# Scores of two 64-wide heads: the third part of the product over 64 rows, both heads issued side by side

**Profiler page.** The page is one execution under the profiler, slowest core; times in us unless marked ns, Lnnn a source line. Parts: engine busy times, 40 slices in busy tenths (PEclk is TensorE's granted clock), DMA queues, the critical chain, the costliest instruction groups (busy, mean ns, idle before and its releaser), DMA issues.

```text
span 2314.7 us, 31110 instructions
## 1 busy us (share of the span) xinstructions
PE 1923.7 (83%) x10159; PEld 1101.8 (48%) x10159; DVE 1392.9 (60%) x3031; ACT 1225.2 (53%) x1822; POOL 201.5 (9%) x209
## 2 busy tenths in 40 slices
PE   6999999947499999999469999849928999934893
PEld 2555555536355555555222222238814555534773
DVE  3777777651667776667584442143476666676665
ACT  3555565513365566655349999723335555533451
POOL 0000000013000000000000000044400000003432
PEclk9999999968799999999779999959959999966997
DMA  9300000021100000000100000032110000020311
GB/s 227 2 1 1 1 0 0 1 93 50 55 13 22 21 21 12 18 21 19 28 1 1 1 0 1 1 118 71 48 35 8 13 20 10 19 93 21 88 42 52
DMA packets 87173, 72.19 MB, mean 31 GB/s; under 512 B 29184, under 2 KB 76048, under 8 KB 86800
## 3 DMA queue, kind: packets, MB, share of 16 engines
q1 hardware_dynamic: 80912, 57.94, 10.1%
q0 software_dynamic: 6144, 12.76, 1.7%
HBM read 47.81 MB, written 22.67 MB: 30 GB/s over the span
## 4 chain that ended last, share of the span: by engine, by line
PE 60%; issue 13%; DVE 13%; POOL 6%; ACT 5%; DMA 2%; SPq 0%; ACTq 0%; DVEq 0%; POOLq 0%
PE ot L1233 10%; PE s L1216 6%; PE s L773 5%; PE ot L784 5%; PE s L1218 5%; PE ot L3022 5%; PE s L3047 4%; PE mm L741 4%; POOL f_rows L2197 3%; POOL sp_outs L2204 3%; PE mm L1256 2%; ACT probs L3100 2%; DVE stats L310 1%; PE mm L761 1%; PE mm L796 1%
## 5 line engine op out<-in xcount | busy, mean ns | idle before, releaser
L1335 ACT ACTIVATE probs<-s,zeros 128x1024 f32<-128x1024 f32 (+4 forms) x384 | 343.7, 918 | 304.6 <-PE s L1218 192.1
L1412 DVE TENSOR_TENSOR big_c<-big_c,probs 128x1024 f32<-128x1024 f32 (+4 forms) x288 | 249.8, 896 | 82.1 <-ACT probs L1335 80.6
L1233 PE MATMUL ot<-probs,big_c 128*64 128x512 f32 (+3 forms) x1280 | 296.6, 576 | 0.0
L3100 ACT ACTIVATE probs<-s,zeros 128x1024 f32<-128x1024 f32 x256 | 267.0, 1112 | 34.4 <-PE s L3047 32.7
L1216 PE MATMUL s<-a1d_q_rows,a1d_k_high 128*128 128x512 f32 (+3 forms) x384 | 157.9, 412 | 8.2 <-DVE a1d_x_lo L1023 8.2
L773 PE MATMUL s<-q_ch,k_ch 128*128 128x512 f32 (+3 forms) x384 | 154.9, 503 | 0.0
L878 ACT ACTIVATE probs<-s,zeros,half 128x1024 f32<-128x1024 f32 (+7 forms) x128 | 106.6, 833 | 88.5 <-PE s L773 79.4
L3047 PE MATMUL s<-q_ch,k_ch 64*128 64x512 bf16 x512 | 142.4, 386 | 9.0 <-ACT probs L3100 7.1
L784 PE MATMUL ot<-probs 128*128 128x512 f32 (+3 forms) x384 | 148.6, 496 | 0.1
L1218 PE MATMUL s<-a1d_q_rows,a1d_k_low 128*128 128x512 f32 (+3 forms) x384 | 143.1, 373 | 0.0
L3022 PE MATMUL ot<-probs,wide_w 128*32 128x512 f32 x1024 | 137.4, 610 | 1.1 <-ACT probs L3100 0.4
(11 more groups left out here) (366 smaller groups left out, 3580.6 us busy)
## 6 DMA issues: line engine op xcount, KB each, us to landing
out_w<-rec_dram SPq DMA_DIRECT2D x48, 256.0 KB, 3.8
f_w_raw<-in_f_w SPq DMA_DIRECT2D x16, 512.0 KB, 6.9
f_rows<-zero_row SPq DMA_DIRECT2D x4, 1518.0 KB, 15.8
f_rows_in<-f_rows SPq DMA_DIRECT2D x12, 396.0 KB, 4.7
f_raw<-in_f_w SPq DMA_DIRECT2D x8, 514.0 KB, 7.8
f_rows_in<-f_rows SPq DMA_DIRECT2D x8, 330.0 KB, 5.8
nrm<-sp_outs SPq DMA_DIRECT2D x4, 512.0 KB, 5.1
nrm_ch<-sp_outs SPq DMA_DIRECT2D x4, 512.0 KB, 4.7
```

The costliest lines, as they stand in the source:

```text
L1233: ins = nc.tensor.matmul(ot[h * DK:(h + 1) * DK, a:z], v[:, b, k, 0 if shared else h, :], probs[:, (2 * k + h) % RING, a:z], start=(k == 0 ...
L1335: nc.scalar.activation(probs[:, i % RING, low:T], s[h][:, low:T], ACT.Exp, bias=zeros[:], scale=scale).then_inc(exp_done.sem, 1)
L1412: nc.vector.tensor_tensor(part, part, probs[:, i % RING, low_of(k):T], ALU.add).then_inc(summed.sem, 1)
L3100: nc.scalar.activation(probs[:, (k % 2) * G2 + h, :], s[i % 2][:], ACT.Exp, bias=zeros[:], scale=D2 ** -0.5).then_inc(exp_done.sem, 1)
```

**Old kernel.**

- median of 3 runs: 2317.22 us (2316.61 to 2318.05)
- profiled execution: 2316.57 us, its span 2314.7 us
- busy over the span: PE 1923.7 us (83%), VectorE 1392.9 us (60%), ScalarE 1225.2 us (53%)
- chain that ended last: PE 60%, issue 13%, VectorE 13%, GpSimd 6%, ScalarE 5%
- second product of the scores, L1218: 384 + 256 matmuls, 143.1 + 101.3 us as recorded
- exponentials of the two layers, L1335: 384 instructions, 343.7 us

**Reference program.**

```python
# second attention, 16 heads
allowed = (i < n//2) & (j < n//2) | (i >= n//2) & (j <= i)
q = (x @ Wq + bq); k = (x @ Wk + bk); v = (x @ Wv + bv)      # per head: n x 64
scores = where(allowed, einsum('bhqd,bhkd->bhqk', q / sqrt(64), k), -inf)
out = einsum('bhqk,bhkd->bhqd', softmax(scores), v) @ Wo

# fourth attention, 8 heads, k and v of width 64 shared by all heads, no mask
sim = einsum('bhid,bjd->bhij', q * 64 ** -0.5, k)
out = einsum('bhij,bjd->bhid', softmax(sim), v) @ Wo
```

**Patch.** The score of a step is issued for both heads together: first the products with `k_over` of head 0, those of head 1 (in the second attention with the mask's product behind them), all over 128 rows, and then, for each chunk of at most 512 queries, the product with `k_under` of head 0 over rows 0 to 63 and that of head 1 over rows 64 to 127, one behind the other. q low x k low is no longer computed in the fourth attention. The signals of both heads come at the end of these. The wait for the exponential of the step before is now ahead of each head's first product. Pieces and output projections go behind the product with v of their step, and so do the copies that take them up.

```diff
--- before.py
+++ after.py
@@ -1058,8 +1058,8 @@
 
             pieces = [("q", 0), ("q", 1)] + ([] if shared else [("k", 0), ("k", 1), ("v", 0), ("v", 1)])
             NP, NQ = len(pieces), sum(x != "v" for x, _ in pieces)
-            slots = {0: 0, 8: 1} if shared else {0: 0, 2: 1, 4: 2, 7: 3, 10: 4, 13: 5}
-            INVERT_AT, SCALE_AT, OUT_AT, ADD_AT = 5, 10, (12, 15), (13, 15)
+            slots = {0: 0, 4: 1} if shared else {0: 0, 1: 1, 2: 2, 3: 3, 5: 4, 6: 5}
+            INVERT_AT, SCALE_AT, OUT_AT, ADD_AT = 5, 10, (6, 7), (13, 15)
             first_banks = [m(0), m(1)] if shared else [x[:, c * CH:(c + 1) * CH] for x in (s0, s1, ot) for c in range(2)]
 
             stage_loaded = going_on("direct_stage_loaded", PAIRS, 16)
@@ -1205,21 +1205,25 @@
                         ins = nc.tensor.matmul(bank, w_lo[:, w], x_hi[:, cols], start=False, stop=True)
                     ins.then_inc(projected.sem, 1)
 
-                def score(turn, b, k, h):
-                    u, i = 2 * b + h, b * STEPS + 2 * k + h
-                    if k == 0 and h == 0:
+                def score(turn, b, k):
+
+                    if k == 0:
                         pe.wait_ge(stacked.sem, stacked.here(turn, (b + 1) * NQ))
-                    wait(pe, exp_done, turn, i - 1)
-                    dst, keys = s[h], slice(k * P, (k + 1) * P)
+                    keys = slice(k * P, (k + 1) * P)
+                    for h in range(2):
+                        u = 2 * b + h
+                        wait(pe, exp_done, turn, b * STEPS + 2 * k + h - 1)
+                        for a, z in chunks(low_of(k), T):
+                            nc.tensor.matmul(s[h][:, a:z], k_over[u][:, keys], q_rows[:, u, a:z], start=True, stop=False)
+                            if masked and k >= HALF and a == low_of(k):
+                                nc.tensor.matmul(s[h][:, a:a + P], ident_b, mask_kq, start=False, stop=False)
                     for a, z in chunks(low_of(k), T):
-                        own = masked and k >= HALF and a == low_of(k)
-                        nc.tensor.matmul(dst[:, a:z], k_over[u][:, keys], q_rows[:, u, a:z],
-                                         start=True, stop=False)
-                        ins = nc.tensor.matmul(dst[:, a:z], k_under[u][:, keys], q_rows[:, u, a:z],
-                                               start=False, stop=not own)
-                        if own:
-                            ins = nc.tensor.matmul(dst[:, a:a + P], ident_b, mask_kq, start=False, stop=True)
-                    ins.then_inc(scored.sem, 1)
+                        for h in range(2):
+                            u, rows = 2 * b + h, slice(h * DK, (h + 1) * DK)
+                            ins = nc.tensor.matmul(s[h][:, a:z], k_under[u][rows, keys], q_rows[rows, u, a:z],
+                                                   start=False, stop=True)
+                            if z == T:
+                                ins.then_inc(scored.sem, 1)
 
                 def product(turn, b, k):
 
@@ -1262,18 +1266,16 @@
                         alone = first and b == 0
                         earlier = unit_before(turn, b)
                         for k in range(TB):
-                            for h in range(2):
-                                i = 2 * k + h
-                                score(turn, b, k, h)
-                                if h and k:
-                                    product(turn, b, k - 1)
-                                elif h and not alone:
-                                    product(*earlier, TB - 1)
-                                    sum_keys(*earlier)
-                                if i in slots and not (last and b):
-                                    piece(*group_at(turn, b), slots[i])
-                                if i in OUT_AT and not alone:
-                                    out_quad(*earlier, OUT_AT.index(i))
+                            score(turn, b, k)
+                            if k:
+                                product(turn, b, k - 1)
+                            elif not alone:
+                                product(*earlier, TB - 1)
+                                sum_keys(*earlier)
+                            if k in slots and not (last and b):
+                                piece(*group_at(turn, b), slots[k])
+                            if k in OUT_AT and not alone:
+                                out_quad(*earlier, OUT_AT.index(k))
                     if last:
                         product(turn, 1, TB - 1)
                         sum_keys(turn, 1)
@@ -1338,8 +1340,8 @@
                                     copy_out(*earlier)
                                 if i == 2 and not alone:
                                     copy_rows(*earlier)
-                                if i in slots and not (last and b):
-                                    copy_piece(*group_at(turn, b), slots[i])
+                                if h and k in slots and not (last and b):
+                                    copy_piece(*group_at(turn, b), slots[k])
                     if last:
                         copy_out(turn, 1)
                         copy_rows(turn, 1)
@@ -1439,8 +1441,8 @@
                             for h in range(2):
                                 i = 2 * k + h
                                 add_up(turn, b, k, h)
-                                if i in slots and not (last and b):
-                                    take_rest(*group_at(turn, b), slots[i])
+                                if h and k in slots and not (last and b):
+                                    take_rest(*group_at(turn, b), slots[k])
                                 if i == INVERT_AT and not alone:
                                     invert(*earlier)
                                 if i == SCALE_AT and not alone:
```

**Forecast.** The prediction took TensorE to bound both attention stretches. Shared slots save 69 us, shape changes cost 33 us and waits 6 us, leaving 30 us of gain: 2287 us, range 2262 to 2312.

**Outcome.** The kernel now needs 1.3% less time.

The changed kernel takes 2287.85 us (median of 4 runs, 2287.05 to 2289.26), the one before 2317.64 us in the same comparison. The ratio is 0.9874, 95% interval 0.9862 to 0.9886. That is 29.8 us less.

What follows compares the result with a forecast made beforehand.

Steps and rivals of the forecast that it cites:

- the two heads' matmuls side by side, less the changes of shape: Second and fourth attention, products with low k: 69 us saved by shared slots, 33 us lost to shape changes, 36 us remain.
- order and place: Steps of both attentions: the tighter order, with exponentials beginning only after the whole score, adds 6 us of waits.
- TensorE bounds both layers, so what leaves it there shortens the kernel: Second and fourth attention: TensorE is busy 336.7 of 350 us and 189.9 of 190 us, so saved work is saved time.
- The halves run at once, a pair takes one slot of 0.23 us: Products with low k: two heads share each slot, saving 29 us in the fourth attention and 40 us in the second.
- A change of the array's shape costs 0.17 us: Every step gets a third shape change, to half the rows, at 0.17 us: 33 us over 64 + 128 steps.
- Slots less changes stay as gain, 36 us: Both attentions: of 69 us of shared slots, 33 us goes to shape changes and 36 us remain.
- The tighter order costs 6 us of waits: Both exponentials begin only after the whole score; bare steps hardly wait, short masked ones have less slack: 6 us taken off.

**Why the prediction was right in its total and not in two of its terms.**

The forecast was 2287 us, the measured time is 2287.85, against 2317.6 before. The total is made of other parts than the forecast had, so its closeness is luck. In what follows a slot is the distance between the starts of two matmuls of 512 columns, 0.23 us; the shape is the rows and columns of the array that a matmul uses; and a bare step is one of 128 keys with no projection or output product in it:

| part | forecast | measured | how |
|---|---|---|---|
| the two heads' matmuls side by side, less the changes of shape | -36 us | -17.2 us | new order over 128 rows 2305.04, with the halves 2287.85 |
| order and place | +6 us | -12.9 us | 2317.93 beside 2305.04 |

**TensorE bounds both layers, so what leaves it there shortens the kernel.** Right in the main for the fourth attention. In the second it was right on average only: TensorE was busy for 337 of 350 us, and yet stood before projections and output products until VectorE had their input or bank ready, in short waits at fixed places of each batch.

**The halves run at once, a pair takes one slot of 0.23 us.** Right. Four matmuls over 64 rows take 0.66 us, and 1.14 us when both heads are put on the same half; that kernel takes 2335.0 us, 47 us more.

**A change of the array's shape costs 0.17 us.** Nearly right, a little too low. The forecast took it from the slow first matmul behind the product with v. With two changes more in each step of the fourth attention, and in those of the second that have two chunks of queries, the kernel took 2326.0 us; in the fourth every one cost 0.20 to 0.21 us, so that 192 steps pay 38 us and not 33.

**Slots less changes stay as gain, 36 us.** This step failed. With 0.20 us for a change 31 us of TensorE's work go, but 17.2 us of time. In the fourth attention 13.4 us of 16.6 arrive (64 steps at 0.46 less 0.20 us); in the bare steps the second head's first product now waits about 0.1 us for ScalarE's exponential, and such a step takes 3.75 us where the forecast had 3.6 (3.91 before). In the second attention 4.0 us of about 14 arrive (an estimate of 40 us of slots by columns, less 0.20 us in 128 steps). The waits for VectorE ahead of the projections took 9 of the missing 10: from the new order over 128 rows to the halves those of q and k grew from 3.0 to 10.9 us and that of v from 11.0 to 12.3 us. That these waits take the gain is borne out by a run with the last projection of v one step later, where the wait of v is gone and those of q and k are still there: the halves then give 6.9 us in the second attention.

**The tighter order costs 6 us of waits.** This step failed in its sign. The forecast looked at the exponentials alone, whose cost is there (first products of both heads ahead of the second ones: 3.0 to 3.5 us), and not at the projections and output products, which the change moves too. Behind the product with v instead of between the scores of the two heads they gave 15.9 us: with this place and that of the copies that go with it changed, and the scores as before, the kernel took 2301.5 against 2317.4 us.

The main cause of the measured 29.8 us has two parts: 17.2 us from the two heads' 64-row matmuls sharing slots, net of what the changes of shape (0.20 us in each of 192 steps) and the new waits take, and 15.9 us from putting the projections and output products behind the product with v, where they wait less for VectorE, less 3.5 us that the joined order of the scores costs. The forecast's two errors, 19 us each way, cancelled by luck.

**What to carry to other kernels.**

Two matmuls over 64 rows with different halves of the array share a slot if they are issued side by side, but each change of shape costs nearly what one shared slot gives back: here 0.20 against 0.23 us for 512 columns, so at least two pairs should stand in one run of the same shape, and the shapes should be grouped. When a diff also moves other work, price that move by itself, by what each moved instruction waits for; here it was nearly half of the gain. And an engine that is 96% busy over a stretch can still be held by another at fixed points: look at who it waits for, one batch long, before all of its saved work is booked as time. Moving the last projection of v, which stood waiting for VectorE for 12.3 us in all, by one step gave 12.1 us more.

**What the runs showed of the hardware that was not expected.**

The cost of a change of shape came out the same in three directions: the first slot is 0.43 us and not 0.23 from the product with v (64 columns) to 128 by 128, from 128 by 128 to 64 rows, and from 64 rows back. The change into the product with v stands once in every step of all the kernels, so no run prices it. And head 1's matmul over 64 rows costs nothing that can be seen beside head 0's: two pairs with one change take 0.66 us, which leaves 0.20 us for the change when the two slots of 0.23 us are taken away.
